# Patch sums and idle transpositions moved in the tokenizer of a fused early-fusion kernel

### What is the reference?

```python
x = features.reshape(b, c, h, s, w, s)
reduce_feats = x.mean((3, 5)).reshape(b, c, hw).transpose(0, 2, 1)      # the patch sums
unf = x.transpose(0, 1, 2, 4, 3, 5).reshape(b, c, hw, n).transpose(0, 2, 3, 1)
q = _ln(reduce_feats, ln_q_w, ln_q_b) @ Wq.T
kv = _ln(unf, ln_kv_w, ln_kv_b) @ Wkv.T
...
attn = jax.nn.softmax(jnp.einsum('bhpd,bhpnd->bhpn', q * scale, k), axis=-1)
aggre = jnp.einsum('bhpn,bhpnd->bhpd', attn, v)
aggre = aggre.transpose(0, 2, 1, 3).reshape(b, hw, c)
return reduce_feats + aggre @ proj_w.T + proj_b
...
dots = jnp.einsum('bhid,bhjd->bhij', q, k)          # first attention
attn = jax.nn.softmax(dots, axis=-1)
```

### What was edited?

In the tokenizer `next_patches(0)` moves from ahead of the first scores to behind the second pair's score products, and `next_patches(1)` from there to behind the third pair's. TensorE gets 3 and 6 idle transpositions ahead of the third and fourth pair's spreading products of the first value part, and 6 ahead of the transposed queries. The 22 at the tokenizer's end go. In attention the groups of 14, 7, 7, 7, 7 and 7 ahead of the first units become six groups of 4; the 14 ahead of a task in the third unit stay.

```diff
@@ TensorE, values(n, last)
                                 stats_back(n + 1)
                                 keep_busy(4, n + 1)
                             pe.wait_ge(s["p2"], n + 1)
+                        elif not last:
+                            keep_busy((0, 0, 3, 6)[pair], n + 1)
                         for side, c in enumerate(chunks(pair)):
...
                         if not last and pair == 2:
+                            keep_busy(6, n + 1)
                             transposed_queries(n + 1)
@@ TensorE, end of the tokenizer
                 values(1, True)
                 output(1)
-                keep_busy(22)
@@ VectorE, scores(n, last)
                         if pair == 1 and not last:
+                            v.wait_ge(s["rfT"], 1)
+                            next_patches(0)
+                        if pair == 2 and not last:
                             next_patches(1)
@@ VectorE, body
                     queries(0, step)
-                v.wait_ge(s["rfT"], 1)
-                next_patches(0)
                 scores(0, False)
@@ TensorE, attention stage
                         if at < LAG_T:
-                            keep_busy(14 if at == 0 else 7)
+                            keep_busy(4)
```

### What does the profiler show before the change?

The page is one execution under the profiler, slowest core; times in us unless marked ns, Lnnn a source line. Parts: engine busy times, 40 slices in busy tenths (PEclk is TensorE's granted clock), DMA queues, the critical chain, the costliest instruction groups (busy, mean ns, idle before and its releaser), DMA issues. The chain is left out here.

```text
span 400.7 us, 7645 instructions; the slowest of 8 cores (397.4 to 400.7 us)
## 1 busy us (share of the span) xinstructions
PE 357.7 (89%) x2656; PEld 214.9 (54%) x2656; DVE 286.4 (71%) x659; ACT 235.2 (59%) x628; POOL 180.2 (45%) x198
## 2 busy tenths in 40 slices
PE   8879798998899999899989988999779788899994
PEld 3253233357667677567767666766636433444432
DVE  1667969875899889999998888943757353666332
ACT  2453222724899999899979966844123463337350
POOL 2094680351493349897998559881031100110000
PEclk9999959998999999999999996999899999999997
DMA  8993300670039003801380000000000006000700
GB/s 196 347 330 95 142 1 2 181 172 2 15 94 242 7 32 114 215 0 31 101 224 5 2 2 1 2 2 2 0 0 2 0 2 160 2 0 2 180 0 21
DMA packets 12875, 29.33 MB, mean 73 GB/s; under 512 B 3460, under 2 KB 9636, under 8 KB 12324
## 3 DMA queue, kind: packets, MB, share of 16 engines
q1 hardware_dynamic: 12836, 28.83, 25.8%
HBM read 23.66 MB, written 5.16 MB: 72 GB/s over the span
## 5 line engine op out<-in xcount | busy, mean ns | idle before, releaser
L1261 ACT ACTIVATE a_e<-a_s,a_nmx 128x384 f32<-128x384 f32 x192 | 110.4, 594 | 19.8 <-DVE a_nmx L1363 18.9
L1363 DVE TENSOR_REDUCE a_nmx<-a_s 128x1 f32<-128x384 f32 x192 | 96.4, 549 | 15.5 <-PE a_s L1085 15.2
L1095 PE MATMUL a_t<-w,a_e 128*128 128x128 f32 x576 | 79.8, 276 | 0.6 <-POOL a_e L1009 0.6
L1095 PEld LDWEIGHTS a_t<-w,a_e 128*128 128x128 f32 x576 | 68.6, 142 | 7.0 <-POOL a_e L1009 1.2
L1009 POOL TENSOR_SCALAR a_e<-a_e,a_ratio 128x384 f32<-128x384 f32 x96 | 54.8, 590 | 37.7 <-DVE a_ratio L1373 37.2
L2009 ACT ACTIVATE k_gl<-k_l 128x768 f32<-128x768 f32 x36 | 27.4, 808 | 24.9 <-PE k_l L1933 24.9
L1261 ACT ACTIVATION_READ_ACCUMULATOR a_e<-a_s,a_nmx 128x1 f32 x192 | 41.6, 217 | 0.0
L1085 PE MATMUL a_s<-a_ke,a_qe 96*128 96x384 bf16 x96 | 27.1, 338 | 6.2 <-ACT a_e L1261 5.3
L1933 PE MATMUL k_l<-k_hTr,w 64*128 64x384 f32 x144 | 28.8, 513 | 2.6 <-ACT k_gl L2009 1.5
L1267 ACT COPY a_dt<-a_t 128x384 f32<-128x384 f32 x48 | 23.4, 488 | 10.9 <-PE a_t L1095 10.6
L1085 PE MATMUL a_s<-n_ke,n_qe 96*128 96x384 bf16 x96 | 25.7, 331 | 4.1 <-SPq L975 2.0
(11 more groups left out here) (391 smaller groups left out, 669.5 us busy)
## 6 DMA issues: line engine op xcount, KB each, us to landing
w<-pack_dram SPq DMA_DIRECT2D x1, 3478.0 KB, 29.2
n_scratch<-n_parts SPq DMA_DIRECT2D x12, 288.0 KB, 2.8
k_wb<-k_gates SPq DMA_DIRECT2D x8, 384.0 KB, 6.3
n_qe<-n_scratch SPq DMA_DIRECT2D x12, 192.0 KB, 3.7
n_ke<-n_scratch SPq DMA_DIRECT2D x12, 192.0 KB, 4.2
a_qe<-n_scratch SPq DMA_DIRECT2D x12, 192.0 KB, 3.6
a_ke<-n_scratch SPq DMA_DIRECT2D x12, 192.0 KB, 4.4
x_r<-x_dram SPq DMA_DIRECT2D x4, 512.0 KB, 9.7
```

Source lines behind the costliest of these rows:

```text
L1095: mm = pe.matmul(t_ps[at % 2][:, 128 * j:128 * j + 128], E[at % RING][:, m, 128 * j:128 * j + 128], W("ident"), start=(m == 0), stop=(m == ...
L1261: act.activation(E[at % RING][:, m, :], s_ps[u % 2][:, m, 0:L], ACT.Exp, bias=nmx[:, u % 4, m:m + 1], accum_out=z[n % 2][:, u, m:m + 1]).t ...
L1363: v.tensor_reduce(nmx[:, u % 4, m:m + 1], s_ps[u % 2][:, m, 0:L], AX_X, ALU.max, negate=True).then_inc(s["mx"], 1)
```

### What were the times without the change?

| | before |
|---|---|
| time, median of 3 runs | 403.95 us (403.54 to 405.53) |
| the profiled execution's own time | 402.45 us |
| its span, slowest core (all: 397.4 to 400.7) | 400.7 us |
| TensorE busy | 357.7 us (89%) |
| VectorE busy | 286.4 us (71%) |
| ScalarE busy | 235.2 us (59%) |
| GpSimd busy | 180.2 us (45%) |
| DMA read, written | 23.66 MB, 5.16 MB |

### Faster or slower?

New time over old: 0.9891, so faster.

| | before | after |
|---|---|---|
| time, median | 403.88 us (403.54 to 405.53, 4 runs) | 400.02 us (399.22 to 400.52, 4 runs) |
| ratio, with its 95% interval | | 0.9891 (0.9857 to 0.9926) |
| the profiled execution's own time | 402.45 us | 400.16 us |
| its span, slowest core (all) | 400.7 us (397.4 to 400.7) | 398.4 us (393.4 to 398.4) |
| mean span of its eight cores | 398.8 us | 395.7 us |

A forecast was written before the change was run, and what follows sets the result against it. The prediction took short chains between engines, not one engine, to bound the kernel where the change acts. Its four sites summed as 0.5 + 1.7 + 0.4 + 1.9 = 4.5 us, so 399.5 us, range 396.5 to 403.5.

The forecast's parts named there:

- The value part: First image pair's value part: idle transpositions in TensorE's gaps hold its clock; 2.5 us at two chances in three, 1.7 us.
- the 2.5 us named for a clock that holds: Value part: if the clock holds, some 2.5 us reach VectorE's next stage, after about 1 us for fillers.
- The fillers' own price: Value part: idle transpositions that stand in the way of work cost about 1 us.
- The tokenizer's end: Dropping the 22 transpositions frees little, as SyncE waits for the last transfer almost as long; 0.4 us.
- Attention's first units: As attention begins, fewer idle transpositions let the third score product and ScalarE's exponential start earlier; 1.9 us.
- The start: First scores: moving a patch sum starts them earlier, but the softmax also needs GpSimd's deviations; 0.5 us.
- The way to a slower kernel: Stage boundary: TensorE idles longer, then runs attention at half clock; fillers only delay value products; near 406 us, slower 0.09.

### Why the prediction came out right, and which of its terms did not

The time was forecast at 399.5 us (396.5 to 403.5) and measured at 400.02 us, 1.1% under the 403.88 us of before (ratio 0.9891, 0.9857 to 0.9926). The main cause is that idle transpositions no longer stand ahead of real work: on the mean of the eight cores the boundary between the tokenizer's and attention's block got 1.4 us shorter and attention's first units gave 1.8 us. New ones, put where TensorE's clock fell, gave 0.5 us on the mean core and 1.5 to 2.8 us on the four that had lost their clock. The first softmax ended 0.8 us earlier, of which the moved patch sums account for 0.4 us at most, and 1.4 us were lost again later.

That the total came within 0.6 us of the forecast is partly luck. The four places together give the forecast's 4.5 us in the traces, but the block boundary gave about 1 us more than counted, the value part 1.2 us less on the mean core, and the 1.4 us lost later were in no term.

**The value part (forecast 1.7 us): right in mechanism.** The forecast said that transpositions in TensorE's gaps would keep its clock at 2.4 GHz. Before, the stretch from the softmax to the output's addition took 15.0 to 15.2 us on four cores and 17.5 to 18.8 us on the other four; after, 16.0 us on all eight. With these transpositions alone taken out again the kernel took 402.0 us, and four of its cores fell back to 17.7 to 19.1 us. On the core that the forecast was read from the stretch went from 18.8 to 16.0 us, so the 2.5 us named for a clock that holds came out as 2.8 us. The fillers' own price was put at 1 us and measured at 0.8 us. What the forecast didn't see is that it read the slowest core: four cores had held their clock anyway and now pay the 0.8 us. The transpositions help the cores that lost their clock at the cost of those that held it; even the mean core gains, 1.1 us against the kernel that only lacks them. A variant without the last 6, which fill no gap, kept the clock on all cores and gave seven of them their 15.2 us back.

**The tokenizer's end (forecast 0.4 us): the step that failed.** The forecast held that SyncE's wait for the last transfer ends almost as late as TensorE's 22 transpositions, since SyncE waited only 0.5 us more for TensorE. That row was of one core. The eight waited 0.3 to 2.1 us for TensorE, and the core that was read had the longest wait for its transfer (5.2 us, where the others had 3.8 to 5.1). From VectorE's last instruction to attention's first maxima the eight cores went from 3.95 to 2.59 us on the mean, and with the 22 alone put back they were at 3.87 us again, at 400.95 us for the kernel. The term was mis-sized: 1.3 us instead of 0.4. With the 22 gone the gap does go with the transfer: in the two profiles of the changed kernel it was 2.41 us where SyncE had waited 3.5 to 3.9 us for the transfer, and 3.00 and 3.06 us where it had waited 4.7 and 4.8 us. What failed was taking one core's 5.2 us as the usual length: the mean wait was 4.5 us before and 4.2 us after. Carried on to 5.2 us, those gaps give about 3.5 us, an estimate, which would have left a gain of 0.4 us.

**Attention's first units (forecast 1.9 us): right.** The 14 transpositions at half clock (3.19 us) held up the third unit's scores and with them ScalarE. This was so on five cores, whose stretch from attention's first maxima to the next image's normalised tokens took 8.0 to 8.2 us; the other three, at full clock, had 7.0 us already. On the mean that stretch went from 7.67 to 6.99 us and the one behind it, to that image's first scores, from 31.70 to 30.55 us: 1.8 us. With the longer groups alone put back the kernel took 401.84 us, and 1.6 us of this came back in the trace.

**The start (forecast 0.5 us): the right reason, and not to be seen in the time.** The forecast was that the tokenizer's scores start earlier but the softmax also waits for GpSimd's deviations, 10.56 us for 64 elements a partition. The scores did start 0.7 to 2.5 us earlier, and from the deviations' end to the softmax's end the mean went from 9.89 to 9.51 us, 0.4 us. The other 0.4 us of the earlier softmax lie ahead of the deviations' end (31.38 us before, 31.00 after) and are there with the patch sums put back too (30.91 us), so they are not the move's; their cause stays open. With both patch sums alone put back the kernel took 399.25 us (ratio to before 0.9871, 0.9807 to 0.9935), which can't be told from the changed kernel's 400.02 and 399.54 us.

**The way to a slower kernel (406 us) did not come.** It was that TensorE, with the 22 gone, idles longer at the boundary and then runs attention's start at half clock. TensorE does idle longer there, 3.07 us where it was 2.02 us, and the clock does fall behind it on all eight cores. But it had fallen on five of them before, and with the 22 put back and 2.02 to 2.17 us of idle time it fell on six within the first units. At half clock a group of 4 transpositions takes 1.06 us, and ScalarE's gap is 0.22 or 0.23 us on every core: VectorE and ScalarE set the pace there, not TensorE.

**Not foreseen: what was lost again.** From the next image's first scores to the end the eight cores took 268.8 us before and 270.1 us after, 269.9 us in the second profile of the changed kernel. The kernels with one part put back, and the variant, all had 270.1 to 270.7 us, so none of the parts alone brings it. The code there is the same. Where TensorE's clock falls differs. As an example, these are stretches at 284 to 326 us: start and end, length, busy time of PE, PEld, DVE, ACT and POOL, then PEclk, the granted clock, then DMA share and GB/s. First core 0 before, then core 1 after:

```profile
284.00:296.00 12.00, 9.79 (x60) 6.43 (x60) 5.78 (x13) 1.85 (x5) 3.07 (x8) 0.88 0.00 0
296.00:308.00 12.00, 11.00 (x70) 6.87 (x70) 8.22 (x32) 4.44 (x9) 1.33 (x1) 1.00 0.01 2
308.00:326.00 18.00, 14.22 (x79) 6.64 (x79) 8.94 (x24) 10.51 (x15) 1.32 (x1) 1.00 0.00 1
```

```profile
284.00:296.00 12.00, 9.85 (x53) 5.69 (x52) 6.18 (x13) 2.20 (x5) 3.07 (x8) 0.76 0.00 0
296.00:308.00 12.00, 12.00 (x67) 7.45 (x66) 6.93 (x29) 4.09 (x8) 1.33 (x1) 0.86 0.01 2
308.00:326.00 18.00, 14.05 (x79) 6.22 (x77) 9.05 (x25) 10.90 (x16) 1.32 (x1) 1.00 0.00 0
```

Core 0 took 268.2 us for this last part and core 1 took 270.4 us. Over the whole of it the mean granted clock of the eight cores was 0.971 before and 0.965 after. That an earlier start shifts these falls to a worse place is not shown; the kernel before was profiled once, and one of its cores had 271.5 us too.

### What carries over to other kernels?

An idle transposition is worth its time only where TensorE would otherwise wait and where its clock is then seen to fall; at the end of the block, and ahead of the product that the next engine waited for, it was pure delay here. Read a wait at a block's end on every core before pricing it: here it ran from 0.3 to 2.1 us, and the slowest core had one of the smallest. And where a clock falls on some cores only, judge a remedy by the slowest core and by the price it puts on the others.

### What did the runs show of the hardware?

Two gaps of TensorE, 0.66 and 0.85 us, with work between, stood ahead of a fall from 2.4 to 1.2 GHz on four cores of eight, and with the same instructions and the same gaps the other four kept full speed. With the first gap at 0.18 us and the second filled, all 48 cores of six profiles kept it. The two levels are plain in the trace: 14 transpositions take 1.70 us at 2.4 GHz and 3.19 us at 1.2 GHz. The Trainium skill, page "TensorE: Matmul & The Clock Gate", section "What's actually happening" in Part 1, says that the monitor's window runs freely and doesn't restart with the kernel. The trace agrees with this as far as it goes: without the transpositions in the value part, one core fell and another kept full speed although both came to the third pair's product at the same time after their own start, 45.36 and 45.40 us. It doesn't show what decided between them.

The boundary between the two blocks was never shorter than 2.41 us, from VectorE's last instruction to the first maxima, on any core of any profile. That was on cores of the kernels without the 22 transpositions; with them in place no core came under 3.85 us.
